# Causal attention in steps of four heads on alternating PSUM banks, with an earlier turn of the shifted queries

## The edit

Scores, maxima, shifted scores and exponentials are made in four steps of four heads each instead of two groups of eight. A step uses one bank (s % 2) and one half of the rows: one mask matmul, then four score matmuls on the same 64 rows. A step waits only for the reading of the step two before it, which used the same bank. E gets four parts. The shifted queries of the next tile are turned right after the first two steps of shifted scores; ScalarE copies them between the second and third exponentials, and copies the queries of the tile three ahead after the third. The turn of the keys moves behind the first half of the values.

```diff
+    STEP = 4
+    STEPS = NH // STEP
...
-        E = sb("E", [P, 2, 2, HALF, P])
+        E = sb("E", [P, STEPS, STEP, P])
...
-                def exponentials(t, r):
-                    act.wait_ge(s_ST, 2 * t + r + 1)
+                def exponentials(t, s):
+                    act.wait_ge(s_ST, STEPS * t + s + 1)
                     if t:
-                        act.wait_ge(s_O, 2 * (t - 1) + r + 1)
-                    nc.scalar.activation(E[:, r, :, :, :], ST[:, :, :, :], ACT.Exp, scale=SCALE).then_inc(s_E, 1)
+                        act.wait_ge(s_O, 2 * (t - 1) + s // 2 + 1)
+                    nc.scalar.activation(E[:, s, :, :], ST[:, s % 2, :, :], ACT.Exp, scale=SCALE).then_inc(s_E, 1)
...
                 for t in range(NB):
                     exponentials(t, 0)
-                    if t + AHEAD < NB:
-                        queries(t + AHEAD)
                     exponentials(t, 1)
                     if t + 1 < NB:
                         shifted_queries(t + 1)
+                    exponentials(t, 2)
+                    if t + AHEAD < NB:
+                        queries(t + AHEAD)
+                    exponentials(t, 3)
...
-                def maxima(t, r):
-                    dve.wait_ge(s_S1, 2 * t + r + 1)
-                    out = m[:, t % 2, r * 8:(r + 1) * 8].rearrange("p (i j) -> p j i", j=2)
-                    nc.vector.reduce_max(out, S1[:, :, :, :], axis=AXX).then_inc(s_max, 1)
+                def maxima(t, s):
+                    dve.wait_ge(s_S1, STEPS * t + s + 1)
+                    nc.vector.reduce_max(m[:, t % 2, :].rearrange("p (r i j) -> p r j i", r=2, j=2)[:, s // 2, s % 2, :], S1[:, s % 2, :, :], axis=AXX).then_inc(s_max, 1)
...
                     if t + SHIFTED < NB:
                         maxima(t + SHIFTED, 0)
+                        maxima(t + SHIFTED, 1)
                     if t + AHEAD < NB:
                         keys(t + AHEAD)
                     if t + SHIFTED < NB:
-                        maxima(t + SHIFTED, 1)
+                        maxima(t + SHIFTED, 2)
+                        maxima(t + SHIFTED, 3)
                         negated(t + SHIFTED)
...
-                def masked(out, side, r, rows_used, left, right, done):
-                    for j in range(2):
-                        nc.tensor.matmul(out[:, j, :, :], sh.ident16[:, :], mask[:, side, :, :], start=True, stop=False, skip_group_check=True)
-                    for i in range(HALF):
-                        for j in range(2):
-                            rows = slice(j * SLOT, j * SLOT + rows_used)
-                            last = nc.tensor.matmul(out[:, j, i, :], left[rows, r * HALF + i, :], right[rows, r * HALF + i, :],
-                                                    start=False, stop=True, skip_group_check=True)
+                def masked(out, side, s, rows_used, left, right, done):
+                    nc.tensor.matmul(out[:, s % 2, :, :], sh.ident16[:, :], mask[:, side, :, :], start=True, stop=False, skip_group_check=True)
+                    half, j = divmod(s, 2)
+                    rows = slice(j * SLOT, j * SLOT + rows_used)
+                    for i in range(STEP):
+                        last = nc.tensor.matmul(out[:, j, i, :], left[rows, half * HALF + i, :], right[rows, half * HALF + i, :],
+                                                start=False, stop=True, skip_group_check=True)
                     last.then_inc(done, 1)
...
-                    if 2 * t + r:
-                        pe.wait_ge(s_max, 2 * t + r)
-                    masked(S1, 0, r, PARTS, qT[:, t % 2, :, :], kT[:, t % 4, :, :], s_S1)
...
+                    if STEPS * t + s >= 2:
+                        pe.wait_ge(s_max, STEPS * t + s - 1)
+                    masked(S1, 0, s, PARTS, qT[:, t % 2, :, :], kT[:, t % 4, :, :], s_S1)
...
-                    if 2 * t + r:
-                        pe.wait_ge(s_E, 2 * t + r)
-                    masked(ST, 1, r, PARTS + 1, kT[:, t % 4, :, :], qT2[:, t % 2, :, :], s_ST)
...
+                    if STEPS * t + s >= 2:
+                        pe.wait_ge(s_E, STEPS * t + s - 1)
+                    masked(ST, 1, s, PARTS + 1, kT[:, t % 4, :, :], qT2[:, t % 2, :, :], s_ST)
...
-                    pe.wait_ge(s_E, 2 * t + r + 1)
+                    pe.wait_ge(s_E, STEPS * t + 2 * half + 2)
...
                 for t in range(NB):
                     shifted_scores(t, 0)
+                    shifted_scores(t, 1)
                     if t:
                         turned_back(t - 1)
+                    if t + 1 < NB:
+                        shifted_turned(t + 1)
                     if t + AHEAD < NB:
                         queries_turned(t + AHEAD)
                     if t + SHIFTED < NB:
                         scores(t + SHIFTED, 0)
-                    shifted_scores(t, 1)
+                        scores(t + SHIFTED, 1)
+                    shifted_scores(t, 2)
+                    shifted_scores(t, 3)
+                    values(t, 0)
                     if t + AHEAD < NB:
                         keys_turned(t + AHEAD)
-                    values(t, 0)
                     if t + SHIFTED < NB:
-                        scores(t + SHIFTED, 1)
-                    if t + 1 < NB:
-                        shifted_turned(t + 1)
+                        scores(t + SHIFTED, 2)
+                        scores(t + SHIFTED, 3)
                     values(t, 1)
```

More of the change, by code:

```diff
@@ L2762, in causal_attention @@
         cx = sb("cx", [P, NB, D])
-        maskf = sb("maskf", [P, 2, HALF, P])
-        mask = sb("mask", [P, 2, HALF, P], BF16)
+        maskf = sb("maskf", [P, 2, STEP, P])
+        mask = sb("mask", [P, 2, STEP, P], BF16)
         stats = sb("stats", [P, NB, 6])
@@ L2780, in causal_attention @@
         on = sb("on", [P, NH, HD])
-        S1 = ctx.enter_context(nc.psum_tensor("ca_S1", [P, 2, HALF, P], F32))
-        ST = ctx.enter_context(nc.psum_tensor("ca_ST", [P, 2, HALF, P], F32))
+        S1 = ctx.enter_context(nc.psum_tensor("ca_S1", [P, 2, STEP, P], F32))
+        ST = ctx.enter_context(nc.psum_tensor("ca_ST", [P, 2, STEP, P], F32))
         TQ = ctx.enter_context(nc.psum_tensor("ca_TQ", [P, NG, P], F16))
@@ L2814, in _ @@
                 nc.gpsimd.affine_select(out=maskf[:, 0, :, :], in_=maskf[:, 0, :, :], compare_op=ALU.is_ge, fill=LOW,
-                                        base=0, pattern=[[0, HALF], [-1, P]], channel_multiplier=1).then_inc(s_mask, 1)
+                                        base=0, pattern=[[0, STEP], [-1, P]], channel_multiplier=1).then_inc(s_mask, 1)
                 nc.gpsimd.affine_select(out=maskf[:, 1, :, :], in_=maskf[:, 1, :, :], compare_op=ALU.is_ge, fill=LOW,
-                                        base=0, pattern=[[0, HALF], [1, P]], channel_multiplier=-1).then_inc(s_mask, 1)
+                                        base=0, pattern=[[0, STEP], [1, P]], channel_multiplier=-1).then_inc(s_mask, 1)
                 nc.gpsimd.memset(ks[:, :, :, PARTS:PARTS + 1], 1.0).then_inc(s_set, 1)
@@ L2857, in queries @@
                     if t >= 2:
-                        act.wait_ge(s_S1, 2 * (t - 1))
+                        act.wait_ge(s_S1, STEPS * (t - 1))
                     nc.scalar.activation(qT[:, t % 2, :, :], TQ[:, :, :], ACT.Copy).then_inc(s_qT, 1)
@@ L2863, in shifted_queries @@
                     if t >= 2:
-                        act.wait_ge(s_ST, 2 * (t - 1))
+                        act.wait_ge(s_ST, STEPS * (t - 1))
                     nc.scalar.activation(qT2[:, t % 2, :, :], T2[:, :, :], ACT.Copy).then_inc(s_q2, 1)
-                def exponentials(t, r):
-                    act.wait_ge(s_ST, 2 * t + r + 1)
+                def exponentials(t, s):
+                    act.wait_ge(s_ST, STEPS * t + s + 1)
                     if t:
-                        act.wait_ge(s_O, 2 * (t - 1) + r + 1)
-                    nc.scalar.activation(E[:, r, :, :, :], ST[:, :, :, :], ACT.Exp, scale=SCALE).then_inc(s_E, 1)
+                        act.wait_ge(s_O, 2 * (t - 1) + s // 2 + 1)
+                    nc.scalar.activation(E[:, s, :, :], ST[:, s % 2, :, :], ACT.Exp, scale=SCALE).then_inc(s_E, 1)
                 for c in range(NB // Q):
@@ L2908, in scales @@
                                                    op0=ALU.mult, op1=ALU.mult).then_inc(s_shift, 1)
-                def maxima(t, r):
-                    dve.wait_ge(s_S1, 2 * t + r + 1)
-                    out = m[:, t % 2, r * 8:(r + 1) * 8].rearrange("p (i j) -> p j i", j=2)
-                    nc.vector.reduce_max(out, S1[:, :, :, :], axis=AXX).then_inc(s_max, 1)
+                def maxima(t, s):
+                    dve.wait_ge(s_S1, STEPS * t + s + 1)
+                    nc.vector.reduce_max(m[:, t % 2, :].rearrange("p (r i j) -> p r j i", r=2, j=2)[:, s // 2, s % 2, :], S1[:, s % 2, :, :], axis=AXX).then_inc(s_max, 1)
                 def negated(t):
-                    dve.wait_ge(s_max, 2 * t + 2)
```

(43 more changed lines are left out.)

## The computation

```python
def _L3_xattn_ref(query, key, value):
    NUM_HEADS = 16; HEAD_DIM = 16; CHUNK = 128; SCALE = HEAD_DIM ** (-0.5)
    ...
        scores = jnp.einsum('bhqd,bhkd->bhqk', q, kj) * SCALE
        scores = jnp.where(causal[None, None], -jnp.inf, scores)
        new_m = jnp.maximum(m, scores.max(axis=-1, keepdims=True))
        exp_c = jnp.exp(scores - new_m)
        new_s = s * exp_old + exp_c.sum(axis=-1, keepdims=True)
        out = out * (s / new_s) * exp_old + jnp.einsum('bhqk,bhkd->bhqd', exp_c / new_s, vj)
    ...
x = x + jnp.tanh(g_xattn[3]) * _L3_xattn_ref(_layernorm(x, axis=-1), ctx_2048, ctx_2048)
```

## Baseline

| what | value |
|---|---|
| time, median of 3 runs | 2540.09 us (2536.3 to 2545.84) |
| profiled execution: its own time, its span | 2550.38 us, 2548.7 us |
| TensorE matmul, share of the span | 81% |
| VectorE, ScalarE, GpSimd | 70%, 60%, 35% |
| first exponentials of tile 0 start | at 2316.82 us |
| first exponentials of tile 14 start | at 2431.15 us |
| granted TensorE clock, 2315 to 2346 us | 0.92 |
| granted TensorE clock, 2346 to 2380 us | 0.90 |
| granted TensorE clock, 2380 to 2443 us | 0.99 to 1.00 |

### Its profile

How to read it: one execution, slowest core, us unless ns; L and a number is a source line. 1 busy time by engine, 2 the same in 40 slices (tenths; PEclk the granted TensorE clock), 3 DMA queues, 4 the chain that set the end, 5 groups by cost and what they waited for, 6 DMA issues and landing times. The chain is left out here.

```text
span 2548.7 us, 50934 instructions
## 1 busy us (share of the span) xinstructions
PE 2066.7 (81%) x17553; PEld 1141.6 (45%) x17553; DVE 1796.1 (70%) x3525; ACT 1521.6 (60%) x2776; POOL 888.3 (35%) x811
## 2 busy tenths in 40 slices
PE   4867999999978868999846588888888888567856
PEld 1334656565545644888423233333333333334433
DVE  5776755555555577333558699999999999666865
ACT  3454533333346755333232799999999999454555
POOL 4730000000014614000410377777777776314401
PEclk9778999999989979999957555555555555687989
DMA  6351111212231062222220155544555555110101
GB/s 196 85 225 61 67 66 66 66 68 65 69 118 49 3 261 67 60 69 55 65 91 0 34 92 92 92 92 92 92 92 92 92 92 92 25 46 22 29 1 34
DMA packets 384218, 195.63 MB, mean 77 GB/s; under 512 B 312283, under 2 KB 355547, under 8 KB 381915
## 3 DMA queue, kind: packets, MB, share of 16 engines
q1 hardware_dynamic: 380957, 184.73, 29.2%
q0 software_dynamic: 3072, 8.39, 1.0%
HBM read 95.25 MB, written 23.09 MB: 46 GB/s over the span
## 5 line engine op out<-in xcount | busy, mean ns | idle before, releaser
L2325 ACT ACTIVATE qa_e<-qa_S,qa_nb,qa_sq 128x512 uint8<-128x512 f32 (+1 forms) x805 | 709.3, 891 | 15.6 <-DVE qa_nb L2340 9.0
L2336 DVE TENSOR_REDUCE qa_mx<-qa_S 128x1 f32<-128x512 f32 x1024 | 637.0, 682 | 24.8 <-PE qa_S L2291 22.4
L2291 PE MATMUL qa_S<-qa_kT,qa_qb 128*128 128x512 f16 x1024 | 535.6, 611 | 114.2 <-ACT qa_e L2325 102.7
L2267 POOL CAST qa_pT<-qa_eT 128x2048 bf16<-128x2048 uint8 x256 | 483.9, 1894 | 209.5 <-DMA qa_eT<-qa_e 155.3
L2291 PEld LDWEIGHTS qa_S<-qa_kT,qa_qb 128*128 128x128 f16 x1024 | 90.3, 107 | 455.1 <-ACT qa_e L2325 439.5
L1116 POOL MEMSET rms_nothing<- 128x512 f16 x1 | 0.5, 525 | 580.9 <-POOLq L3324 580.9
L973 PE MATMUL moe_G<-hT,moe_W 128*128 (+1 forms) x792 | 193.7, 381 | 7.1 <-DVE moe_zero L941 7.1
L982 PE MATMUL moe_O<-moe_W,moe_ap 128*128 (+1 forms) x1584 | 194.5, 273 | 4.1 <-DVE moe_ap L937 4.1
L913 ACT ACTIVATE moe_ap<-moe_a 128x512 f16<-128x512 f32 x132 | 83.1, 630 | 192.1 <-DVE moe_a L935 192.1
L2300 PEld LDWEIGHTS qa_O<-qa_V,qa_pT 128*128 128x128 bf16 x4096 | 162.3, 107 | 74.8 <-issue 66.7
L973 PE MATMUL moe_U<-hT,moe_W 128*128 (+1 forms) x792 | 193.8, 381 | 0.0
(11 more groups left out here) (435 smaller groups left out, 3418.1 us busy)
## 6 DMA issues: line engine op xcount, KB each, us to landing
moe_wb<-weights_T SPq DMA_DIRECT2D x264, 128.0 KB, 2.8
moe_W<-in_moe_w SPq DMA_DIRECT2D x40, 384.0 KB, 11.5
moe_W<-in_moe_w SPq DMA_DIRECT2D x11, 1152.0 KB, 14.5
moe_xs_rows<-rms_nothing SPq DMA_DIRECT2D x46, 128.0 KB, 1.9
moe_ys_rows<-moe_ys SPq DMA_DIRECT2D x23, 256.0 KB, 2.1
conv_rows<-conv_parts SPq DMA_DIRECT2D x16, 256.0 KB, 3.6
qa_eT<-qa_e SPq DMA_TRANSPOSE x256, 3.1
conv_qst<-conv_rows SPq DMA_DIRECT2D x96, 32.0 KB
```

The lines of the kernel that those rows point to most:

```text
L2267: nc.gpsimd.tensor_copy(pT[:, u % RING, :, :].rearrange("p (b r) q -> p b r q", r=2), pairs).then_inc(s_cast, 1)
L2291: nc.tensor.matmul(S[:, bank(m), :], qb[:, g // 2, j, g % 2, :], kT[:, g, q * QW:(q + 1) * QW], start=True, stop=True).then_inc(s_S, 1)
L2325: nc.scalar.activation(e8[:, u % RING, q * QW:(q + n) * QW], S[:, b:b + n, :].rearrange("p b c -> p (b c)"), ACT.Exp, bias=nb[:, u % 2:u % ...
L2336: nc.vector.reduce_max(mx[:, i, q:q + 1], S[:, bank(m + q), :], axis=AXX).then_inc(s_mx, 1)
```

## A guess before measuring

TensorE was taken to set the pace of an undisturbed tile. Tiles 3 to 12 us more, weight-work tiles 2 us, prologue and last two tiles about 3 us: 8 to 17 us more, likeliest 13 us, so 2553 us, range 2540 to 2567.

## Measured

Change in run time: +0.66%.

| what | before | after |
|---|---|---|
| time, median of 11 runs | 2540.05 us (2532.41 to 2550.47) | 2558.32 us (2548.09 to 2563.41) |
| ratio, 95% interval | 1 | 1.0066 [1.0049, 1.0083] |
| span of the profiled execution | 2548.7 us | 2552.4 us |
| first statistics of the layer, first statistics of the next | 2284.33, 2443.92 us | 2278.05, 2446.92 us |
| the layer, difference of the two | 159.59 us | 168.87 us |

The change made the kernel slower by 0.66%, which is 16.8 us of the 2540, with 12.4 and 21.1 us at the ends of the interval. In the traces the layer grew by 9.28 us. The work ahead of the layer is the same code; it came out 6.28 us shorter in this trace than in the one before, so the two spans are no measure of the change, and the layer alone is compared.

The account below looks back on a forecast made before the run.

Parts of the forecast that it names:

- TensorE's work, 0.88 us a tile for the pace and 0.8 us for the switches: Score matmuls: each eight on one half of the rows lose about 0.22 us; eight more group switches a tile cost 0.1 us each.
- The idle 0.54 us goes, the keys' turn waits 0.0 to 0.6 us: TensorE's idle on the shifted queries' copy goes, 0.54 us; the keys' turn waits for a later copy, 0.0 to 0.6 us.
- 8.4 to 9.0 us a tile: Tile time with TensorE's work and the keys' wait, against 8.17 us averaged over the first fourteen: 3 to 12 us more.
- Tiles with weight work on VectorE stay above 9 us, 2 us more: Tiles with 3.8 us of weight work on VectorE were to stay above 9 us, adding 2 us.
- Prologue and the last two tiles, 3 us: Start of the layer and its last two tiles: about 3 us more.
- The sum, 13 us: Whole kernel: 8 to 17 us more, likeliest 13 us.
- The rival, faster by way of the waits: One-sided matmuls keep pace, switches are free; 0.54 us of fourteen tiles and 8.6 us of waits go: about 2524 us, chance 0.08.

## Looking back

### Why the prediction was right in size, and where its steps missed

The main cause of the 16.8 us is TensorE's own work: a full-height mask matmul now stands between the four score matmuls on the upper rows and the four on the lower rows, so the two halves no longer overlap, and within the scores TensorE changes twice as often between full-height and half-height matmuls. Four one-sided score matmuls last 0.39 us where eight on both halves lasted 0.40 us, and a pair of steps takes 1.30 us where a group of eight heads took 0.87 us. TensorE's work in an undisturbed tile rose from 6.72 us (7.26 us less 0.54 us idle) to 8.15 us (the tile of the changed kernel with the copy of the queries one place earlier, which leaves no wait for it). Three runs bear it out. The kernel before with its scores written as four on the upper and four on the lower rows, both masks still ahead of them, took the time of before (0.9999 [0.9988, 1.001]). With only the second mask put between those halves it took 2568.17 us, ratio 1.0109 [1.0092, 1.0126]. The changed kernel with both masks ahead of eight alternating scores took 2539.68 us, ratio 1.0004 [0.999, 1.0019], where the interval leaves at most 4.8 us.

Much of the cost falls on the start of the layer, where TensorE runs at the lower of its two clock levels (a granted clock of 0.50, 1.2 of 2.4 GHz). In the first trace the changed kernel lost 4.19 us up to tile 1 and 5.32 us in the tiles 1 to 13. Both masks ahead of alternating scores brought back 4.0 us of the first part, but only 1.2 us of the second: there the new order alone holds a tile at 8.42 to 8.67 us. The clock also rises later. In the four traces of kernels that have no mask between the halves it rose 35 to 36 us into the layer, in the four of kernels that have one 42, 43, 53 and 66 us into it. Why it does so no run shows.

In the layer alone the mask between the halves cost 24.1 us in the old order (159.59 to 183.66 us), half of it up to tile 2. The whole change cost 9.28 us there in one pair of traces and 17.4 us in the other (161.00 to 178.43 us). So its new order and its two banks gave back between 5 and 15 of the 24 us, and too little; how much of this range is the clock and how much the order was not separated.

Point by point:

- **TensorE's work, 0.88 us a tile for the pace and 0.8 us for the switches.** The sum held: four pairs of steps at 0.43 us more each make 1.7 us. Some 0.2 us came back, since two of the turns now stand ahead of full-height matmuls instead of the values, and these start 0.45 us after the turn instead of 0.55 us. The reason for the pace was incomplete. The prediction put it on matmuls that stay on one half of the rows. In the kernel before, with four on the upper rows and then four on the lower, the eight last 0.41 us, as long as alternating ones. It is the mask between them that keeps the halves apart. The Trainium skill (TensorEngine Tiling (Array Packing), Key Properties) says that tiles of the array work independently and that a change of tiling mode drains the engine; the traces agree: eight full-height turns ahead of full-height matmuls take 0.45 us from start to start, 56 ns each, at which pace the four score matmuls of a step would be through in 0.22 us, but the next mask starts 0.33 us after the first of them (2413.29 to 2413.62 us), so about 0.1 us goes to the change.
- **The idle 0.54 us goes, the keys' turn waits 0.0 to 0.6 us.** Both held: TensorE waits 0.47 us there, and moving the copy ahead of the third exponentials brought the tile from 8.68 to 8.15 us.
- **8.4 to 9.0 us a tile.** It held, at 8.68 to 8.77 us in each of the tiles 1 to 12.
- **Tiles with weight work on VectorE stay above 9 us, 2 us more.** This step failed. They took 8.68 to 8.77 us as well, and tile 3 fell from 10.90 us. The steps on two banks, or the new order that comes with them, take VectorE's work off the path: the 8.6 us in which TensorE waited for maxima, in 66 us, are gone. No run separates the two. From the start of tile 2 to that of tile 9 the kernel got shorter, from 62.46 to 60.88 us.
- **Prologue and the last two tiles, 3 us.** The size came near, for another reason: the last two tiles cost nothing (0.23 us less), the prologue up to the first exponentials 0.78 us, and tile 0 3.41 us. In tile 0 the granted clock stood at 0.50 until 42 us into the layer, where before it rose 35 us into it.
- **The sum, 13 us.** Measured were 16.8 us [12.4, 21.1], and 11.4 us (ratio 1.0045 [1.003, 1.0061]) when both kernels ran again. In a trace of that second comparison the clock rose two tiles later still, about 66 us into the layer, and the layer took 178.43 us instead of 168.87 us. The clock had no place in the prediction, and that the sum came so near is partly luck: the 3.41 us of tile 0 were not forecast, while the tiles with weight work, from which 2 us more were forecast, got shorter.
- **The rival, faster by way of the waits.** It had the gain right and the price wrong: the waits on maxima did go, while the switches and the lost overlap were paid in full.

Two things stay open. The new order has a limit of its own, so the extra matmuls are not all that lengthens an undisturbed tile: with the matmuls alternating again the tile still took 8.42 us, with waits of 0.74 us on VectorE's copy of the output out of PSUM and 1.11 us on the copy of the queries; a run with both that and the earlier copy was not made. And the layer's traces account for 4.8 or 14.4 us between the changed kernel and that one (168.87 or 178.43 us, and 164.03 us), while the medians differ by 11 to 19 us. The work ahead of the layer, whose code is the same, took from 2269.72 to 2284.33 us in the eight traces, and the clock rises later still in some executions of the changed kernel. The mean granted clock of each execution points to the clock: of the first eleven, the six that took 2558.32 us and more had 0.773 to 0.775, the five others 0.777 to 0.780, and the two traced ones had 0.778 (rise at 42 us) and 0.772 (rise at 66 us). Those six were not traced, so this is not shown.

### What to carry to other kernels

Count TensorE's switches between full-height and half-height matmuls before a group is cut smaller: the mask in front of each group is work of another height, and here four scores between two masks cost TensorE as much as eight (0.39 us against 0.40 us). If smaller steps are wanted for the engines that read them, write the full-height matmuls of two steps together and let the half-height ones of both follow, and signal the two steps one by one; here that brought back the time of before (2539.68 us against 2540.24 us) and no more. When a step moves on one engine, move what it feeds along with it: here a copy left one place too late cost 0.5 us a tile (8.68 us against 8.15 us).

### What the runs showed of the hardware that was not expected

Half-height matmuls on the two halves of the rows overlapped although the program wrote all four of one half first: eight lasted 0.41 us, and their records start in pairs every 60 ns, where four on one half alone start singly every 60 ns. The records do not name the half that each belongs to, so that matmuls of the second half started ahead of some of the first is worked out from this pace. The Trainium skill (TensorE: Matmul & The Clock Gate, The mechanism) has matmuls start strictly in order; the records of this run do not agree with that, and the measurement decides.

The granted clock of one and the same program, from the same start of the layer (2278.05 and 2278.02 us), rose from 0.50 to 1.00 at about 2320 us in one execution and at about 2344 us in another. The records show TensorE busy for 9.5 us and more of each 10 us from 2310 to 2340 us in both. The later rise cost 9.6 us in the layer (178.43 - 168.87).
